# Token quantization moved from the norm stage into attention, and weight products evicted by VectorE

### What does this kernel compute?

```python
xn = layernorm(x)                                   # x: (4, 4096, 1024), no scale or shift
# attention, 8 heads of 256, keys and values from a latent of rank 64
q = (xn @ Wq.T).reshape(b, t, 8, 256)
kv_latent = xn @ Wkv_down.T
k = (kv_latent @ Wk_up.T).reshape(b, t, 8, 256)
v = (kv_latent @ Wv_up.T).reshape(b, t, 8, 256)
attn = softmax(einsum('bqhd,bkhd->bhqk', q, k) / 16)
a = einsum('bhqk,bkhd->bqhd', attn, v).reshape(b, t, 2048) @ Wo.T
# feed-forward: activations and weights quantized in blocks of 16 (E2M1 grid, scale = max|block| / 6)
def fp4_linear(x, w): return einsum('bsk,nk->bsn', fp4(x), fp4(w))
h = silu(fp4_linear(xn, w_gate)) * fp4_linear(xn, w_up)     # w_gate, w_up: (2816, 1024)
return x + a + fp4_linear(h, w_down)
```

### What does the change do?

The two token units leave the norm stage: they come after the gate and up weights in the unit list, their tokens are loaded again into the unit buffers, and GpSimd normalizes them in attention. So attention has 70 units instead of 68, placed by the formula of `att_units`. Without them the norm stage's GpSimd needs no negated means: it subtracts the mean directly, and negates all means in one operation at the end. The means are signalled tile by tile. The transposes are spread among the queries in JOBS, W0 comes before K1, and VectorE's order of statistics, casts and norms is rearranged accordingly, with 11 query groups instead of 12. The filler matmuls ahead of W0 and T2 are dropped. ScalarE's eviction of the weight products goes to VectorE, after the first unit's rounding in the next iteration.

```diff
-ORD = [0, 2, 1, 3, 4, 5, 6, 7, 8, 9, 10, 11, 12, 13, 14, 15]
+ORD = [0, 1, 2, 3, 4, 5, 6, 7, 8, 9, 10, 11, 12, 13, 14, 15]
-JOBS = """T0 T1 K0 T2 T3 K1 W0 Q00 Q01 T4 T5 K2 Q02 W1 Q10 Q11 Q12 T6 T7 K3 Q03 Q13 W2 Q20 Q21 Q22 T8 Q23 W3 T9
+JOBS = """T0 T1 K0 T2 T3 W0 K1 Q00 T4 Q01 T5 K2 W1 Q02 Q10 T6 Q11 Q12 T7 W2 K3 Q20 Q03 Q13 W3 Q21 T8 Q22 Q23 T9
           Q30 T10 K4 Q31 T11 Q32 T12 K5 Q33 T13 T14 K6 K7 T15 K8""".split()
...
-UNITS = [("x", t, 0, D) for t in ORD[:2]]
-KA = len(UNITS)
-UNITS += [("g", i, 0, D) for i in range(22)] + [("u", i, 0, D) for i in range(22)]
+UNITS = [("g", i, 0, D) for i in range(22)] + [("u", i, 0, D) for i in range(22)]
 K_GU = len(UNITS)
-K_D = K_GU
+UNITS += [("x", t, 0, D) for t in ORD[:2]]
+K_D = len(UNITS)
...
-    n = KF - KA
-    return range(KA + n * it // 16, KA + n * (it + 1) // 16)
+    return range(KF * it // 16, KF * (it + 1) // 16)
...
# GpSimd
             def inverse_deviation(n, c0, cl):
                 c = slice(c0, c0 + cl)
-                e.wait_ge(s_mv, n + 1)
+                e.wait_ge(s_mv, c0 + cl)
...
-                e.tensor_scalar(out=nmr[:, c], in0=mv[:, c, 0], scalar1=-1.0, scalar2=1.0, op0=ALU.mult,
-                                op1=ALU.mult).then_inc(s_nm, 1)
...
-                                scalar1=nmr[:, t:t + 1], scalar2=rstd[:, t:t + 1], op0=ALU.add,
+                                scalar1=mv[:, t, 0:1], scalar2=rstd[:, t:t + 1], op0=ALU.subtract,
...
-                if p < KA:
-                    if p == 1:
-                        e.wait_ge(s_wcast, 1)
-                    normal(p, xr[LOAD_OF[("x", p)] % 7][:, 0, :])
...
+                    if UNITS[k + 1][0] == "x":
+                        e.wait_ge(d_win[(k + 1) % 3], 16 * (loads_before(k + 1) + 1))
+                        normal(k + 1, win[(k + 1) % 3][:, :])
                     square(k)
# TensorE
-            IDLE = {"T0": 64, "T1": 16, "K0": 16, "W0": 32, "T2": 16}
+            IDLE = {"T0": 64, "T1": 16, "K0": 16}
# ScalarE, after the exponential of event c
-                if c == 1 and it - 1 in VO_AT:
-                    j = VO_AT[it - 1]
-                    e.wait_ge(s_vo, j + 1)
-                    e.activation(out=Wvo[:, j, :].rearrange("p (c n) -> p c n", c=2),
-                                 in_=ps[:, 6 - 2 * (j % 2):8 - 2 * (j % 2), :], func=AF.Identity).then_inc(s_voev, 1)
# VectorE
+            def wvo_evict(j):
+                v.wait_ge(s_vo, j + 1)
+                v.tensor_copy(out=Wvo[:, j, :].rearrange("p (c n) -> p c n", c=2),
+                              in_=ps[:, 6 - 2 * (j % 2):8 - 2 * (j % 2), :]).then_inc(s_voev, 1)
...
+                    if UNITS[k][0] == "x":
+                        v.wait_ge(s_xn, tokens_upto(k))
                     v.wait_ge(d_win[k % 3], 16 * (loads_before(k) + 1))
                     inverted = block_max(k)
                     up = to_grid_up(k - 1)
-                    if k - 2 >= KA:
+                    if k >= 2:
                         from_grid(k - 2)
                     to_grid_down(k - 1, up)
+                    if step == 0 and it - 1 in VO_AT:
+                        wvo_evict(VO_AT[it - 1])
                     if it >= 1 and step == 0:
                         sums_evict(it - 1)
```

More of the change, by code:

```diff
@@ L45 @@
 KLAST = [0, 1, 2, 3, 4, 5, 6, 8]
-QGROUPS = [["Q00"], ["Q01"], ["Q02", "Q10"], ["Q11"], ["Q12", "Q03"], ["Q13", "Q20"], ["Q21"], ["Q22"],
+QGROUPS = [["Q00"], ["Q01"], ["Q02", "Q10"], ["Q11"], ["Q12", "Q20"], ["Q03", "Q13", "Q21"], ["Q22"],
            ["Q23", "Q30"], ["Q31"], ["Q32"], ["Q33"]]
 QGROUP_OF = {q: g for g, qs in enumerate(QGROUPS) for q in qs}
-UNITS = [("x", t, 0, D) for t in ORD[:2]]
-KA = len(UNITS)
-UNITS += [("g", i, 0, D) for i in range(22)] + [("u", i, 0, D) for i in range(22)]
+UNITS = [("g", i, 0, D) for i in range(22)] + [("u", i, 0, D) for i in range(22)]
 K_GU = len(UNITS)
-K_D = K_GU
+UNITS += [("x", t, 0, D) for t in ORD[:2]]
+K_D = len(UNITS)
 UNITS += [("d", i, c0, cl) for i in range(8) for c0, cl in HGR]
@@ L87, in att_units @@
 def att_units(it):
-    n = KF - KA
-    return range(KA + n * it // 16, KA + n * (it + 1) // 16)
+    return range(KF * it // 16, KF * (it + 1) // 16)
 def loads_before(k):
-    return sum(1 for m in range(k % 3, k, 3) if m >= KA and UNITS[m][0] != "h")
+    return sum(1 for m in range(k % 3, k, 3) if UNITS[m][0] != "h")
 def tokens_upto(k):
@@ L181, in build_program @@
     km = at("km", [128, 8], F32, R4 + 27200)
-    qm = at("qm", [128, 12], F32, R4 + 27424)
+    qm = at("qm", [128, 11], F32, R4 + 27424)
     kmx = at("kmx", [128, 1], F32, R4 + 27264)
@@ L270, in load_part @@
                         e.wait_ge(s_apply, 2 * b + 2)
-                        if b < KA:
-                            e.wait_ge(s_xn, b + 1)
                 if kind == "w":
@@ L324, in _ @@
                     lat_transpose(1)
-                    put(0)
             e.wait_ge(s_wcast, 2)
[L327 to L330, removed]
+            for k in range(3):
+                load(k)
             for c in range(2, 8):
                 lat_transpose(c)
-            for k in range(KA, KF):
-                if k == KA:
+            for k in range(KF):
+                if k == 0:
                     e.wait_ge(s_main, N_MAIN)
@@ L391, in inverse_deviation @@
                 c = slice(c0, c0 + cl)
-                e.wait_ge(s_mv, n + 1)
+                e.wait_ge(s_mv, c0 + cl)
                 e.tensor_scalar(out=sd[:, c], in0=mv[:, c, 1], scalar1=1e-5, scalar2=1.0, op0=ALU.add,
                                 op1=ALU.mult).then_inc(s_sd, 1)
-                e.tensor_scalar(out=nmr[:, c], in0=mv[:, c, 0], scalar1=-1.0, scalar2=1.0, op0=ALU.mult,
-                                op1=ALU.mult).then_inc(s_nm, 1)
                 e.wait_ge(s_sd, n + 1)
                 e.tensor_tensor(out=rstd[:, c], in0=sd[:, c], in1=powr[:, 0:cl], op=ALU.pow).then_inc(s_rs, 1)
-                e.wait_ge(s_nm, n + 1)
                 e.wait_ge(s_rs, n + 1)
@@ L419, in _ @@
                 apply(t)
+            e.tensor_scalar(out=nmr[:, :], in0=mv[:, :, 0], scalar1=-1.0, scalar2=1.0, op0=ALU.mult,
+                            op1=ALU.mult).then_inc(s_nm, 1)
+            e.wait_ge(s_nm, 1)
             e.wait_ge(s_b2, 1)
@@ L856, in to_grid_up @@
                 F = UNITS[k][3]
-                if KA <= k < KF:
-                    v.wait_ge(s_mp, k - KA + 1)
+                if k < KF:
+                    v.wait_ge(s_mp, k + 1)
                 else:
-                    v.wait_ge(s_ma, k + 1 if k < KA else KA + k - KF + 1)
+                    v.wait_ge(s_ma, k - KF + 1)
                 v.scalar_tensor_tensor(out=win[k % 3][:, 0:F], in0=Mb[k % 2][:, 0:F], scalar=KADD,
@@ L907, in statistics @@
                 v.wait_ge(s_dv, dv.n)
[L908 to L911, removed]
+                for a in tiles:
+                    v.bn_aggr(out=mv[:, 2 * p + a, :], in_=st[n % 2][:, a, :, :]).then_inc(s_mv, 1)
             def pair(p):
@@ L917, in pair @@
                 if p >= 2:
-                    v.wait_ge(s_mv, p - 1)
+                    v.wait_ge(s_mv, 2 * p - 2)
                 statistics(p, p, (0, 1))
@@ L928, in cast @@
                     v.tensor_copy(out=Wq_b[j % 2][:, 2 * (h % 2):2 * (h % 2) + 2, :], in_=xr[m % 7][:, :, :]).then_inc(s_cast, 1)
[L930 to L938, removed]
             v.wait_ge(s_prep, 6)
@@ L950, in _ @@
             cast(0)
+            pair(4)
             key_norms(0)
-            pair(4)
             pair(5)
+            cast(1)
             key_norms(1)
-            cast(1)
+            pair(6)
             query_norms(0)
-            pair(6)
+            pair(7)
             query_norms(1)
-            pair(7)
+            cast(2)
             key_norms(2)
-            cast(2)
+            cast(3)
             query_norms(2)
-            token_unit(0)
-            cast(3)
+            pair(8)
             query_norms(3)
-            pair(8)
-            key_norms(3)
             pair(9)
             query_norms(4)
+            key_norms(3)
             pair(10)
@@ L977, in _ @@
             pair(14)
-            query_norms(8)
             v.wait_ge(*pair_landed(15))
             v.wait_ge(s_dv, dv.n)
-            v.wait_ge(s_mv, 14)
+            v.wait_ge(s_mv, 28)
             statistics(15, 15, (0,))
             v.wait_ge(d_xl, 16)
-            v.wait_ge(s_mv, 15)
+            v.wait_ge(s_mv, 30)
             statistics(16, 15, (1,))
             key_norms(4)
+            query_norms(8)
             query_norms(9)
-            token_unit(1)
+            key_norms(5)
             query_norms(10)
[L990 to L993, removed]
+            v.wait_ge(d_win[0], 16)
+            to_unit(0, block_max(0))
             key_norms(6)
```

### Where does the old version spend its time?

One profiled execution on the slowest core, in us unless ns is written; L12 is line 12 of the kernel. 1 busy time (PEld: TensorE's weight loads), 2 busy tenths in 40 slices (PEclk: granted clock), 3 DMA queues, 4 the chain that ended last, 5 costly groups with the idle time before them and its releaser, 6 DMA issues.

```text
span 1147.3 us, 19611 instructions; the slowest of 8 cores (1142.1 to 1147.3 us)
## 1 busy us (share of the span) xinstructions
PE 1066.4 (93%) x6227; PEld 425.5 (37%) x6227; DVE 950.5 (83%) x1158; ACT 698.4 (61%) x768; POOL 408.0 (36%) x377
## 2 busy tenths in 40 slices
PE   6788799998999999999999989999999999999998
PEld 5445222222222222222222344444444444444443
DVE  4789868799988988898878787889888888888874
ACT  3458799999999999999999622222222222222220
POOL 6638323333333333333332232333332333223322
PEclk8899799999999999999999998999999999999999
DMA  9991946744443545454443333333333433334333
GB/s 277 339 300 47 179 85 141 140 110 121 115 114 88 124 113 120 105 116 107 113 97 87 73 90 63 99 91 96 82 93 99 96 97 83 94 81 100 90 71 99
DMA packets 163364, 132.90 MB, mean 116 GB/s; under 512 B 140800, under 2 KB 140928, under 8 KB 160320
## 3 DMA queue, kind: packets, MB, share of 16 engines
q1 hardware_dynamic: 153840, 106.28, 37.7%
q0 software_dynamic: 9424, 25.37, 9.1%
HBM read 89.80 MB, written 12.71 MB: 89 GB/s over the span
## 4 chain that ended last, share of the span: by engine, by line
PE 81%; issue 6%; DVE 4%; DMA 3%; POOL 2%; ACT 2%; SPq 0%; DVEq 0%; ACTq 0%; POOLq 0%
PE ps L643 20%; PE ps L615 14%; PE ps L672 13%; PE ps L675 13%; PE ps L694 12%; PE ps L557 4%; PE ps L687 2%; DMA win<-Wg 2%; DVE bm L836 1%; POOL xnb L405 1%; DVE win L850 1%; ACT xnT L739 1%; PE ps L529 1%; DMA xr<-x_tok 1%; PE ps L710 1%
## 5 line engine op out<-in xcount | busy, mean ns | idle before, releaser
L792 ACT ACTIVATE P<-ps,negB 128x1024 bf16<-128x1024 f32 x512 | 516.6, 1287 | 8.0 <-PE ps L615 4.1
L643 PE MATMUL ps<-P,latN 128*64 128x512 bf16 x2048 | 320.1, 392 | 6.0 <-ACT Wvo L797 5.6
L615 PE MATMUL ps<-qT,latT 64*128 64x512 bf16 x1024 | 201.9, 383 | 30.4 <-ACT P L792 1.7
L764 ACT ACTIVATE Mb<-win 128x1024 bf16<-128x1024 f32 (+1 forms) x62 | 62.1, 1002 | 212.3 <-DVE win L850 212.2
L458 POOL TENSOR_TENSOR Mb<-win 128x1024 bf16<-128x1024 f32 (+1 forms) x68 | 125.3, 1843 | 151.9 <-DVE win L850 151.4
L672 PE MATMUL ps<-WgT,xqT 128*128 128x512 bf16 (+1 forms) x768 | 168.6, 363 | 6.1 <-DVE win L1065 6.0
L836 DVE TENSOR_REDUCE bm<-win 128x64 f32<-128x1024 f32 (+1 forms) x132 | 154.1, 1167 | 18.1 <-DMA win<-Wg 8.3
L675 PE MATMUL ps<-WuT,xqT 128*128 128x512 bf16 (+1 forms) x768 | 168.6, 363 | 0.0
L861 DVE SCALAR_TENSOR_TENSOR win<-Mb,win 128x1024 f32<-128x1024 bf16 (+1 forms) x132 | 156.7, 1187 | 13.9 <-POOL Mb L458 10.2
L869 DVE SCALAR_TENSOR_TENSOR Mb<-Mb,win 128x1024 bf16<-128x1024 bf16 (+1 forms) x132 | 159.7, 1210 | 7.5 <-DVE win L861 0.9
L615 PEld LDWEIGHTS ps<-qT,latT 64*128 64x128 bf16 x1024 | 62.8, 92 | 260.5 <-issue 260.5
(11 more groups left out here) (86 smaller groups left out, 662.0 us busy)
## 6 DMA issues: line engine op xcount, KB each, us to landing
xr<-x_tok SPq DMA_DIRECT2D x15, 1024.0 KB, 14.0
win<-Wg SPq DMA_DIRECT2D x22, 512.0 KB, 4.9
win<-Wu SPq DMA_DIRECT2D x22, 512.0 KB, 3.8
xr<-Wq SPq DMA_DIRECT2D x8, 1024.0 KB, 15.8
win<-Wd SPq DMA_DIRECT2D x16, 512.0 KB, 4.0
xo<-x_tok POOLq DMA_DIRECT2D x16, 512.0 KB, 4.4
o_out<-xo POOLq DMA_DIRECT2D x15, 512.0 KB, 3.8
win<-x_tok SPq DMA_DIRECT2D x14, 512.0 KB, 3.9
```

The lines of the kernel that those rows point to most:

```text
L615: mm = e.matmul(ps[:, 2 * (ev % 2) + a, :], latT2[r, c * 128:(c + 1) * 128], qT[r, j, qc * 512:(qc + 1) * 512], start=True, stop=True)
L643: mm = e.matmul(ps[64 * a:64 * a + 64, b + n, :], latN[:, w0:w0 + 64], P[(32 * it + c) % 4][:, a * 512:(a + 1) * 512], start=(c == 0), sto ...
L792: e.activation(out=P[g % 4][:, :].rearrange("p (c n) -> p c n", c=2), in_=src, func=AF.Exp, bias=negB[:, j:j + 1], scale=SCALE).then_inc(s ...
```

### What were the times without the change?

| what | value |
|---|---|
| median of 3 runs | 1150.96 us (1147.87 to 1153.1) |
| the profiled execution | 1148.91 us, span 1147.3 us on the slowest core |
| busy share of the span | PE 93%, VectorE 83%, ScalarE 61%, GpSimd 36% |
| norm stage | 0 to 123.65 us, where the first exponential starts |
| attention | to about 648 us |
| first and second 40 us, DMA busy share | 0.93 and 0.99 |

### What was predicted before the run?

The prediction took the GpSimd-to-TensorE chain to bound the kernel up to the first scores, and ScalarE's exponentials to pace attention. It summed 1151 - 6 + 4 + 1 = 1150, shaded to 1148.5 us, range 1141 to 1155.

### What happened to the run time?

Slower: a run takes 4.8% more time than it did.

The changed kernel takes 1206.42 us (1204.64 to 1207.33, 4 runs) against 1150.96 us before in the same measurement (3 runs): a ratio of 1.0483, with a 95% interval of 1.0449 to 1.0516. It is slower by almost 5%. In some runs the chip was disturbed and took longer, and all medians and comparisons here leave these runs out.

What follows compares the result with a forecast made beforehand.

Steps and rivals of the forecast that it cites:

- the price of the normalization: Norm stage, GpSimd: negated means leave its early pairs, part of the 6 us gain; no term for the subtract.
- Norm stage without the token units: Up to the first scores: token units' normalization and filler matmuls leave the chain; 2.3 + 2.1 + 0.8 + 0.8, or 6 us less.
- The fear that the loads would take it back: Norm stage: loads, keeping DMA engines over 90% busy up to 80 us, might cancel the 6 us gain.
- Weight products on VectorE: Attention: leaving ScalarE frees 4.7 us, but evictions at iterations 6 and 8 come 4.5 us late; 9 us lost, 4 net.
- The rival outcome of the forecast: Attention: buffered exponentials hide VectorE's late evictions, norm stage keeps its whole gain; 1140 us, chance 0.33 for faster by over 0.5%.
- The end of attention: Attention's end: VectorE reaches it about 1 us later, adding 1 us to the sum.

### Why was the prediction wrong?

The forecast was 1148.5 us, 1141 to 1155; the measured time is 1206.42.

**The main cause, and the step that failed: the price of the normalization.** The forecast counted it as a pure saving that GpSimd no longer makes negated means, and gave the subtract that takes their place no price: its sum leaves the tile at the 1.20 us that it took with add and multiply (the median). No row of the trace of before showed a subtract on GpSimd. Subtract and multiply takes 3.78 us on the same 128x1024 tile (the median), and the 32 tiles took 124.7 us instead of 44.4, on an engine that feeds every transposition. With that one operation turned back into an add, and all else of the change kept, the tiles took 1.29 us in the mean, the first exponential came at 114.8 instead of 169.9 us, and the kernel took 1151.97 us. With the subtract alone put into the kernel before, it took 1213.32 us against 1150.24. Shown both ways, the subtract is the slowdown; the job order, the dropped fillers and the operand are not.

The Trainium skill says in "GPSIMD Engine Reference", section 4.1, that GpSimd's elementwise add, multiply and maximum with one input run at roughly line rate. This case's traces agree for add and multiply (1.20 us on GpSimd, where VectorE's scaling of a tile of that size takes 1.21 us). Subtract, which that section does not name, took 3.78 us with the multiply.

**Norm stage without the token units: right in direction, undersized.** The forecast was 6 us less. In the three kernels with the rest of the change and an add in place of the subtract, the first exponential came 8 to 9 us earlier than before (113.4, 114.1 and 114.2 us in the medians of the eight cores, against 122.0 us), even in the two that make the negated means for each pair again. The fear that the loads would take it back did not come true: the DMA engines are at 1.00 from 40 to 80 us with the negated means back, and the stage is still shorter.

**Weight products on VectorE: the mechanism was right, the term too small.** The forecast was that VectorE comes late after iterations with five units and that TensorE's next accumulation waits: two waits of about 4.5 us, 9 lost, 4 net. Three of the four evictions came late; in the changed kernel TensorE waited 3.09, 3.56, 0.28 and 4.75 us. The second and the fourth are the two of the forecast, and near its size. The first was not in it: iteration 4, which it follows, has four units, but VectorE had not worked off an earlier delay. From 238.7 to 277.3 us five units and a wait of 2.7 us for a DMA had taken it 38.6 us where 32 exponentials need 32.3. Putting the evictions back on ScalarE, with the negated means back in both kernels, took attention from 529.8 to 520.3 us in the medians of the eight cores. So they cost 9.6 us net where 4 had been forecast. Besides the third late eviction, the forecast left out what follows a wait. The changed kernel's timeline after the first late eviction (start, us, instruction, idle before):

```profile
338.31 0.65 PE L635 MATMUL ps<-P,latN 128*64 128x512 bf16 x4 [3.09 <-DVE Wvo L1002]
...
339.43 1.07 PE L635 MATMUL ps<-P,latN 128*64 128x512 bf16 x4
339.60 1.11 ACT L784 ACTIVATE P<-ps,negB 128x1024 bf16<-128x1024 f32 x1 [3.03 <-PE ps L607]
...
340.96 1.07 PE L635 MATMUL ps<-P,latN 128*64 128x512 bf16 x4
341.14 1.11 ACT L784 ACTIVATE P<-ps,negB 128x1024 bf16<-128x1024 f32 x1 [0.43 <-PE ps L607]
...
344.12 0.62 PE L635 MATMUL ps<-P,latN 128*64 128x512 bf16 x4
```

After an idle time of 3.09 us TensorE's groups of four matmuls take 1.07 instead of 0.62 us for a while, and exponentials start 1.54 us apart (339.60 to 341.14) instead of 1.01. The granted clock is 0.50 from 339.4 to 342 us and 1.00 again from 343 to 360 us. The Trainium skill gives the clock two levels, 1.2 and 2.4 GHz, in "TensorE: Matmul & The Clock Gate", part 1; the two granted clocks in the trace agree with that. ScalarE, which sets attention's pace, lost 3.03 us in the wait and some tenths on each of the next events.

How the 9.6 us divide between the waits and the lower clock was not measured apart.

The rival outcome of the forecast, that the buffered exponentials hide the late evictions, did not happen: 3.09 us of TensorE's wait became 3.03 us of ScalarE's.

**The end of attention.** A further 1 us was forecast for VectorE reaching the feed-forward late. It was not there: that stage took 499.8 us before and 499.7 us after.

So the sum of the forecast without its failed step was near: with the negated means back, the rest of the change came to 1150.47 us, no different from before (ratio 1.0007, 0.9984 to 1.0030). That it was so near is in part luck: a norm stage that gained 8.6 us where 6 had been forecast offset an attention 7.6 us longer where 4 had been forecast. The parts are worth more apart than together: with the weight products back on ScalarE too, the kernel took 1143.1 us in two runs, some 7 us less than before.

### What carries over to other kernels?

An operation that replaces another on an engine is a new instruction, and needs a duration from a trace of that engine with that very operation; a saved side operation of 0.2 us per pair says nothing about the main one. Before work is moved to an engine that is 86% busy (449.6 of 523.9 us here) and may have no gap at the point where the work is due, count how late it will be there, and add to the stall what the consumer's lower clock costs after it. A part of a change that gains (here 8 to 9 us in the norm stage) can be hidden wholly by another part, so parts are worth timing apart.

### What did the runs show of the hardware?

- GpSimd's tensor-scalar with subtract and multiply takes 3.78 us in the median on a 128x1024 tile, f32 to bf16 (3.77 to 5.91); with add and multiply, on the same operands, 1.20 us (1.19 to 2.23). VectorE shows no such difference in another instruction, scalar-tensor-tensor: on 128x1024 tiles in attention it takes 1.220 us in the mean with add and add, and 1.219 us with add and subtract. What in GpSimd's subtract takes the time was not tried.
- An idle time of 3.09 us on TensorE in attention is followed by matmuls at the lower clock (0.50 granted from 339.4 to 342 us): groups of 1.07 instead of 0.62 us.
